# Products of zeros in the waits of TensorE: a four-layer transformer stack on one core

## The chip, the core and the metric

The kernel runs on one core of a Trainium2 chip. The metric is the device time of one execution in microseconds (us). TensorE multiplies matrices into PSUM (eight banks of 512 fp32 columns), VectorE (DVE) and ScalarE (ACT) do most elementwise work, GpSimd (POOL) some of it, and SyncE (SP) issues most DMA transfers. TensorE's clock has two levels, 2.4 and 1.2 GHz; the profile gives the granted one as a share of the full, so 1.00 and 0.50.

## What is computed

Activations `x` of 2048 tokens by 128 features go through four layers, each `x + attention(layernorm(x))` followed by `x + feed_forward(layernorm(x))`:

```python
x = x + _L0_attn_ref(_layernorm(x), ...)   # 16 heads of 8
x = x + _L0_ffn_ref(_layernorm(x), ...)    # gelu MLP 128-512-128, plus a sparse latent part, own layernorm for its router
x = x + _L1_attn_ref(_layernorm(x), ...)   # 16 heads of 8, rotary
x = x + _L1_ffn_ref(_layernorm(x), ...)    # gelu MLP 128-512-128
x = x + _L2_attn_ref(_layernorm(x), ...)   # 16 query heads of 64, 4 key heads, rotary
x = x + _L2_ffn_ref(_layernorm(x), ...)    # 8 experts, softmax gates of the best 2, own layernorm
x = x + _L3_attn_ref(_layernorm(x), ...)   # 16 heads of 8, bilinear
x = x + _L3_ffn_ref(_layernorm(x), ...)    # 8 experts, SwiGLU, best 2, own normalisation
```

## The kernel before

All activations stay in SBUF, features on the partitions and tokens along the free axis, in CH = 4 chunks of CW = 512 tokens (TT = 16 tiles of 128). The program is a row of stages. Each is one block, in which every engine has its own instruction stream; streams are ordered by semaphores alone, and all engines meet at a barrier at the end of a stage. Each engine works in its program's order, so whatever stands ahead of a wait on TensorE runs before it. An fp32 product is two instructions in the trace, an fp16 product one, each with a weight load of its own.

The stages in order, with the name that their tiles carry: `norm0a`, narrow projection and narrow attention of layer 0, `norm0f`, `ffn0`; `norm1a`, narrow projection (with rotary tables) and narrow attention, `norm1f`, `mlp1`; `norm2a`, wide projection, wide attention, `norm2f`, router 2, experts 2; `norm3a`, narrow projection and attention, `norm3f`, router 3, experts 3. The names with "a" and `norm1f` are single normalisations (`normalise`, five), the other three are double (`normalise_twice`, two outputs).

- **Normalisation** (L52, L135). TensorE forms the means of the four chunks (L93, L186), VectorE subtracts them, ScalarE squares, TensorE forms the variances (L97, L190) into bank 4. ScalarE takes the square root, VectorE the reciprocal in two halves (L125, L229). TensorE spreads each row of it over the partitions by products with `pick` (L103, L196), and VectorE multiplies (L131; L237 and L241). Between the variances and the first pick TensorE has nothing to do.
- **Narrow projection** (`project_narrow`, L256). Eight tiles (four of k, four of q) go through two banks: TensorE L341 (with rotary tables L343 too), then ScalarE's bias L361 (or VectorE L394 and L396 and GpSimd L446), ScalarE L367 and VectorE L402. After tile 0 comes the product L347 on which VectorE's chain of small steps for a common scale hangs (L408 to L420). Tile n waits for tile n-2 to be taken, so the third tile waits for that chain.
- **Narrow attention** (`narrow_attention`, L465). At its end `last_y` adds up four output products (L680). The first three run early; the fourth waits for the last sums to go through DMA, reciprocal, DMA, and a multiply on VectorE (L817). `w_o` is cleared, and then 8 rows of every 32 are loaded. VectorE then adds into `x` (L821).
- **Wide attention** (`wide_attention`, L1012). At its end `sum_up` (L1190), two DMA trips, two multiplies on GpSimd (L1346), and the output product `y` (L1199).
- **MLP** (`mlp`, L1367). All weights land behind one wait, then L1411 and L1406 by turns.
- **Router** (`route`, L1445). After the weights' DMA, 16 logit tiles (L1501) are copied by VectorE (L1522 or L1524); a chain of small steps on VectorE gives the gates, and 16 transposes (L1505) turn them, which VectorE copies out in four pieces (L1560).

Of the kernel before, what the change touches and what calls it, by code (L numbers as in the profile page):

```python
# [44 lines left out]

def after(eng, sem, value):

    if not (isinstance(value, int) and value <= 0):
        eng.wait_ge(sem, value)  # L49


def normalise(nc, psum, name, src, dst, mean_w, pick, eps):  # L52
# [7 lines left out]
    with ExitStack() as ctx:  # L60
# [30 lines left out]
        def _(pe):  # L91
# [43 lines left out]
def normalise_twice(nc, psum, name, src, first, second, mean_w, pick, eps, gain, shift):  # L135
# [4 lines left out]
    with ExitStack() as ctx:  # L140
# [43 lines left out]
        def _(pe):  # L184
# [71 lines left out]
def project_narrow(nc, psum, name, xn, mean_w, wq, wk, bq, bk, turned, rope, q_dram, k_dram, heads, fresh,  # L256
                   k_first_in, q_first_in):

    with ExitStack() as ctx:
# [205 lines left out]
def narrow_attention(nc, psum, name, xn, x, ident16, q_all, k_all, v_ext, q_dram, k_dram, wv, wo, bo, bv,  # L465
# [16 lines left out]
    with ExitStack() as ctx:  # L482
# [134 lines left out]
        def _(pe):  # L617
# [104 lines left out]
            for g in range(G):  # L722
                last_y(g)
# [288 lines left out]
def wide_attention(nc, psum, name, xn, x, ident16, q_hi, q_lo, k_hi, k_lo, exp_scale, wv, wo, inv_dram):  # L1012
# [13 lines left out]
    with ExitStack() as ctx:  # L1026
# [104 lines left out]
        def _(pe):  # L1131
# [97 lines left out]
            sum_up(UNITS - 1)  # L1229
            y(UNITS - 1)  # L1230
# [136 lines left out]
def mlp(nc, psum, name, xn, w1_dram, b1_dram, w2_dram, b2_dram, x):  # L1367

    HB = 4
    with ExitStack() as ctx:  # L1370
# [28 lines left out]
        def _(pe):  # L1399
            pe.wait_ge(w_in, 16 * len(loads))  # L1400
# [44 lines left out]
def route(nc, psum, name, t, w_dram, b_dram, E, gates_t, ident, kind):  # L1445
# [6 lines left out]
    with ExitStack() as ctx:  # L1452
# [582 lines left out]
def block_stack(nc, a, out):  # L2035

    with ExitStack() as ctx:
# [7 lines left out]

        def dram(name, shape, dt=F32):
            return nc.dram_tensor(name, shape, dt).ap()
# [4 lines left out]
        def narrow_layer(n, wq, wk, bq, bk, turned, rope, heads, fresh):  # L2052
# [3 lines left out]
            with ExitStack() as first:  # L2056
                sem = stage_semaphores(nc, first, f"first{n}")
                k_first_in, q_first_in = sem("k_in"), sem("q_in")
                project_narrow(nc, psum, f"proj{n}", xn, mean_w, wq, wk, bq, bk, turned, rope, q, k, heads, fresh,
                               k_first_in, q_first_in)  # L2060
                narrow_attention(nc, psum, f"att{n}", xn, x, ident16, q_all, k_all, v_ext, q, k, a[f"l{n}_wv"],
# [3 lines left out]
        with nc.sbuf_tensor("q_all", [P, 4 * S], F16) as q_all, nc.sbuf_tensor("k_all", [P, 4 * S], F16) as k_all, \  # L2065
                nc.sbuf_tensor("v_ext", [P, TT, H, 32], F32) as v_ext:
            heads = (q_all, k_all, v_ext)
            with nc.Block() as block:
# [10 lines left out]
                def _(dve):  # L2079
                    nc.vector.memset(mean_w[:, :], 1.0 / P)  # L2080

# [5 lines left out]
            normalise(nc, psum, "norm0a", x, xn, mean_w, pick, 1e-5)  # L2087
            narrow_layer(0, a["l0_wq"], a["l0_wk"], a["l0_bq"], a["l0_bk"], None, None, heads, True)
            with nc.sbuf_tensor("router_in0", [P, S], F32) as router_in:
                normalise_twice(nc, psum, "norm0f", x, xn, router_in, mean_w, pick, 1e-5, a["l0_ln_g"], a["l0_ln_b"])  # L2090
# [4 lines left out]
            normalise(nc, psum, "norm1a", x, xn, mean_w, pick, 1e-5)  # L2095
# [3 lines left out]
            normalise(nc, psum, "norm1f", x, xn, mean_w, pick, 1e-5)  # L2099
            mlp(nc, psum, "mlp1", xn, a["l1_w1"], a["l1_b1"], a["l1_w2"], a["l1_b2"], x)  # L2100


        normalise(nc, psum, "norm2a", x, xn, mean_w, pick, 1e-5)
        with nc.sbuf_tensor("exp_scale", [P, 1], F32) as exp_scale, \
# [4 lines left out]
            wide_attention(nc, psum, "att2", xn, x, ident16, q_hi, q_lo, k_hi, k_lo, exp_scale[:, :], a["l2_wv"],  # L2109
                           a["l2_wo"], dram("inv2", (4 * CH, 4, CW)))  # L2110
        with nc.sbuf_tensor("gates2", [8, S], F32) as gates_t, nc.sbuf_tensor("expert_in2", [P, S], F32) as t:
            normalise_twice(nc, psum, "norm2f", x, xn, t, mean_w, pick, 1e-5, a["l2_gamma"], a["l2_beta"])
            route(nc, psum, "route2", t, a["l2_gate"], None, 8, gates_t, ident, "probs")
# [109 lines left out]
```

## Time and profile before

| | us |
|---|---|
| median of 3 runs | 4338.98 (4338.15 to 4343.28) |
| the profiled execution | 4338.36 |
| its span, first to last instruction | 4336.6 |
| TensorE busy | 3814.3 (88%) |
| VectorE busy | 3390.8 (78%) |
| ScalarE busy | 2661.3 (61%) |
| mean granted clock of TensorE | 0.941 |

Rows of a timeline start with the start and the duration in us, then engine, line, operation, output and inputs, and how many instructions were merged; the brackets give the engine's idle time before, and what ended it. Ends of products are modelled by the profile. "PEq L36" is the barrier.

### The profile page before, as it was taken

Reading aid. Unit: us, or ns where it says so; the run is one execution under the profiler, and the core shown is the slowest. Engines: PE = TensorE matmul, PEld = TensorE weight load, DVE = VectorE, ACT = ScalarE, POOL = GpSimd, SP = SyncE. Lnnn points to the kernel's source line nnn. Section 1 sums busy time; section 2 is a strip of 40 time slices with the busy share of each in tenths; the row PEclk is TensorE's granted clock in tenths of the full one; section 3 lists DMA queues with packets and bytes.
Section 4 is the critical chain, followed back from the end, with each engine's and each line's share of the span. In section 5 each row is a group of like instructions: output and inputs, shape, how many; then the busy total and the mean of one; then the engine's idle time right before and its main releaser. Section 6 shows DMA issues by size and latency. Waiting matters only on the chain. (4 is left out here: it accounts for less than half of the span.)

```text
span 4336.6 us, 74135 instructions
## 1 busy us (share of the span) xinstructions
PE 3814.3 (88%) x30090; PEld 1341.2 (31%) x30090; DVE 3390.8 (78%) x3555; ACT 2661.3 (61%) x4847; POOL 404.8 (9%) x315
## 2 busy tenths in 40 slices
PE   5888888688888877799999999999889788888889
PEld 2222223222222232233333333333244322222243
DVE  6999993599999537698888889898411399999455
ACT  2999996269999822245445444544433279999734
POOL 1000000100000015000000000000012200000036
PEclk6999998779999988899999999999989789999989
DMA  2000000110000011000000000000021100000021
GB/s 66 2 5 5 2 5 10 56 19 5 2 5 5 4 37 26 1 6 6 11 6 6 6 11 6 6 11 6 11 83 34 47 7 5 2 5 5 4 76 42
DMA packets 54766, 71.25 MB, mean 16 GB/s; under 512 B 20608, under 2 KB 32529, under 8 KB 53777
## 3 DMA queue, kind: packets, MB, share of 16 engines
q1 hardware_dynamic: 53856, 65.40, 5.6%
q8 instruction: 237, 3.88, 0.4%
q10 hardware_dynamic: 576, 1.18, 0.1%
q14 instruction: 97, 0.79, 0.1%
HBM read 55.41 MB, written 8.00 MB: 15 GB/s over the span
## 5 line engine op out<-in xcount | busy, mean ns | idle before, releaser
L777 DVE TENSOR_REDUCE att_tile_max<-psum 128x2 f32<-128x1024 f32 x1536 | 1745.7, 1211 | 40.6 <-PE psum L625 40.3
L761 ACT ACTIVATE att_probs<-psum 128x512 f32<-128x512 f32 x3072 | 1630.5, 597 | 113.5 <-PE psum L637 77.4
L656 PE MATMUL psum<-att_probs,v_ext 128*32 128x256 f32 x12288 | 984.8, 393 | 29.2 <-ACT att_o_sb L746 29.2
L1268 ACT ACTIVATE att_probs<-psum,exp_scale 128x512 f32<-128x512 f32 x1024 | 619.6, 688 | 574.6 <-PE psum L1165 574.6
L625 PE MATMUL psum<-k_all,q_all 24*128 24x512 f16 x3072 | 627.8, 405 | 248.6 <-DVE att_tile_max L777 186.3
L1287 DVE TENSOR_REDUCE att_tile_max<-psum 128x2 f32<-128x1024 f32 x512 | 626.9, 1224 | 188.0 <-PE psum L1146 179.1
L637 PE MATMUL psum<-q_all,k_all 26*128 26x512 f16 x3072 | 676.3, 388 | 3.7
L1316 DVE TENSOR_TENSOR att_sums<-att_sums,att_probs 128x1024 f32<-128x1024 f32 x448 | 558.7, 1250 | 22.1 <-ACT att_probs L1268 22.1
L1182 PE MATMUL psum<-att_probs,att_v_all 128*64 128x512 f32 x2048 | 495.5, 605 | 0.0
L625 PEld LDWEIGHTS psum<-k_all,q_all 24*128 24x128 f16 x3072 | 145.7, 91 | 931.8 <-DVE att_tile_max L777 841.5
L656 PEld LDWEIGHTS psum<-att_probs,v_ext 128*32 128x32 f32 x12288 | 244.8, 108 | 381.4 <-issue 314.5
L1892 PE MATMUL psum<-expert_in,moe_w 128*128 128x512 f32 (+1 forms) x512 | 255.1, 603 | 0.4 <-DMA moe_w<-in_l_w 0.4
L1146 PE MATMUL psum<-k_hi,q_hi 64*128 64x512 f16 x1024 | 202.9, 393 | 50.8 <-DVE att_tile_max L1287 42.4
L637 PEld LDWEIGHTS psum<-q_all,k_all 26*128 26x128 f16 x3072 | 188.3, 91 | 85.0 <-ACT att_probs L761 62.1
L1182 PEld LDWEIGHTS psum<-att_probs,att_v_all 128*64 128x64 f32 x2048 | 124.3, 136 | 249.9 <-issue 147.1
L1146 PE MATMUL psum<-k_hi,q_lo 64*128 64x512 f16 x1024 | 199.9, 387 | 0.0
L1146 PE MATMUL psum<-k_lo,q_hi 64*128 64x512 f16 x1024 | 199.2, 386 | 0.0
L1959 DVE TENSOR_TENSOR moe_gated<-psum,moe_gate 128x512 f32<-128x512 f32 x64 | 44.0, 687 | 198.3 <-PE psum L1876 186.6
L1876 PE MATMUL psum<-moe_hidden,moe_w 128*128 128x512 f32 x384 | 195.5, 592 | 0.3 <-DVE moe_gated L1959 0.3
L1161 PE MATMUL psum<-q_hi,k_hi 64*128 64x512 f16 x1024 | 194.9, 377 | 0.0
L1165 PE MATMUL psum<-att_m_rows,att_row_unit 64*128 64x512 f16 x1024 | 194.7, 377 | 0.0
L1161 PE MATMUL psum<-q_hi,k_lo 64*128 64x512 f16 x1024 | 194.7, 377 | 0.0
(319 smaller groups left out, 2868.7 us busy)
## 6 DMA issues: line engine op xcount, KB each, us to landing
moe_gate<-gates_dram SPq DMA_DIRECT2D x64, 256.0 KB, 3.3
att_inverse_all<-inv SPq DMA_DIRECT2D x64, 128.0 KB, 2.9
moe_w<-in_l_w SPq DMA_DIRECT2D x24, 256.0 KB, 5.7
k_all<-k SPq DMA_DIRECT2D x36, 96.0 KB
q_all<-q SPq DMA_DIRECT2D x36, 96.0 KB
k<-proj_parts SPq DMA_DIRECT2D x12, 256.0 KB, 2.1
q<-proj_parts SPq DMA_DIRECT2D x12, 256.0 KB, 2.5
att_inverse_all<-inv SPq DMA_DIRECT2D x36, 64.0 KB
```

The lines of the kernel that those rows point to most:

```text
L625: mm = nc.tensor.matmul(psum[:, 2 * (n % 2) + j - j0, :], q_all[rows, g * S + c * CW + qt * P:g * S + c * CW + qt * P + P], k_all[rows, g ...
L637: nc.tensor.matmul(psum[:, bank(("score", s, j)), :], k_all[rows, g * S + kt * P:g * S + kt * P + P], q_all[rows, g * S + c * CW:g * S + c ...
L656: mm = nc.tensor.matmul(psum[32 * j:32 * j + 32, O_BANK, at], v_ext[:, kt, 4 * g + j, :], probs[:, 4 * (s % SLOTS) + j, at], start=kt == 0 ...
L761: nc.scalar.activation(probs[:, 4 * (s % SLOTS) + j, :], psum[:, bank(("score", s, j)), :], ACT.Exp, scale=float(8 ** -0.5) / HALF_SCALE * ...
L777: nc.vector.tensor_reduce(tile_max[:, (p // TT) % 2, j0:j0 + 2, i // CH, i % CH], psum[:, 2 * (n % 2):2 * (n % 2) + 2, :], AX.X, ALU.max). ...
L1146: mm = nc.tensor.matmul(psum[:, j % 2, :], q[rows, 2 * g + j // 2, c * CW + qt * P:c * CW + qt * P + P], key_at(key, g, j, kc * CW, CW), s ...
L1161: nc.tensor.matmul(psum[:, bank(("score", s, j)), :], key_at(key, g, j, kt * P, P), q[rows, 2 * g + j // 2, c * CW:c * CW + CW], start=k = ...
L1182: mm = nc.tensor.matmul(psum[at:at + 64, O_BANK + j // 2, :], v_all[:, kt, 64 * g:64 * g + 64], probs[:, 4 * (s % SLOTS) + j, :], start=kt ...
L1268: nc.scalar.activation(probs[:, 4 * (s % SLOTS) + j, :], psum[:, bank(("score", s, j)), :], ACT.Exp, scale=exp_scale).then_inc(ring_taken, 1)
L1287: nc.vector.tensor_reduce(tile_max[:, (p // TT) % 2, j0:j0 + 2, i // CH, i % CH], psum[:, 0:2, :], AX.X, ALU.max).then_inc(max_taken, 1)
L1316: nc.vector.tensor_tensor(sums[:, u % 2, j:j + 2, :], before, probs[:, at:at + 2, :], ALU.add).then_inc(dve_added, 1)
L1892: nc.tensor.matmul(psum[:, k % 4, :], w1[:, e, j * P:(j + 1) * P], t[:, bass.ds(c * CW, CW)], start=True, stop=True).then_inc(h_ready, 1)
```

## The change

A new class `Filler` holds one fp16 tile of zeros, 128 x 512, cleared once by VectorE in the first stage. `products(bank, n)` issues n products of it with itself into a PSUM bank, without a semaphore; nobody reads them, and what is written to that bank afterwards overwrites them. They are put in at these places, always on TensorE's stream:

- both normalisations: 18 behind the variances, ahead of the waits for the picks (8 places)
- narrow projection: 24 ahead of the third tile's wait (3 places)
- narrow attention: 16 ahead of the last output product's wait (3 places)
- wide attention: 40 behind the last sums, after a wait for the last maximum to be taken (long past by then), ahead of the last `y`
- MLP of layer 1: 12 ahead of the wait for the weights
- routers: 10 ahead of the wait for the weights; 36 ahead of the wait for the gates, after a new wait for the last logits to be copied (2 places each)

That is 408 products. Everything else in the diff hands the object through.

```diff
+class Filler:
+    def __init__(self, nc, ctx, psum):
+        self.nc, self.psum = nc, psum
+        self.zeros = ctx.enter_context(nc.sbuf_tensor("zeros", [P, CW], F16))
+
+    def products(self, bank, n):
+        for _ in range(n):
+            self.nc.tensor.matmul(self.psum[:, bank, :], self.zeros[:, 0:P], self.zeros[:, :], start=True, stop=True)
...
-def normalise(nc, psum, name, src, dst, mean_w, pick, eps):
+def normalise(nc, psum, filler, name, src, dst, mean_w, pick, eps):
...
                 nc.tensor.matmul(psum[32 * c:32 * c + 32, VAR_BANK, :], mean_w[:, 0:32], part(squares, c),
                                  start=True, stop=True).then_inc(var_ready, 1)
+            filler.products(7, 18)
             pe.wait_ge(centred_ready, CH)
...
 (normalise_twice)
+            filler.products(7, 18)
             pe.wait_ge(centred_ready, CH)
...
 (project_narrow)
             for n, (i, c) in enumerate(tiles):
+                if n == 2:
+                    filler.products(7, 24)
                 after(pe, turned_done if rope is not None else value_ready, n - 1)
...
 (narrow_attention)
             for g in range(G):
+                if g == G - 1:
+                    filler.products(1, 16)
                 last_y(g)
...
 (wide_attention)
             sum_up(UNITS - 1)
+            pe.wait_ge(max_taken, 2 * STEPS)
+            filler.products(0, 40)
             y(UNITS - 1)
...
 (mlp)
         def _(pe):
+            filler.products(2, 12)
             pe.wait_ge(w_in, 16 * len(loads))
...
 (route)
         def _(pe):
+            filler.products(7, 10)
             pe.wait_ge(w_in, 16 * n_loads)
...
                                  stop=True).then_inc(logit_ready, 1)
+            pe.wait_ge(logit_taken, TT)
+            filler.products(0, 36)
             pe.wait_ge(gates_ready, 1)
...
 (block_stack)
+        filler = Filler(nc, ctx, psum)
...
                     nc.vector.memset(mean_w[:, :], 1.0 / P)
+                    nc.vector.memset(filler.zeros[:, :], 0.0)
```

## Rows read from the trace of the kernel before

**Rows 1.** The page: busy time by engine, and TensorE's clock in 40 slices.

```profile
PE 3814.3 (88%) x30090; PEld 1341.2 (31%) x30090; DVE 3390.8 (78%) x3555; ACT 2661.3 (61%) x4847; POOL 404.8 (9%) x315
...
PEclk6999998779999988899999999999989789999989
```

**Rows 2.** Windows of TensorE: stretch, length, busy us (instructions), clock, DMA share, GB/s.

```profile
16.80:20.80 4.00, 0.02 (x1) 0.93 0.00 0
20.80:23.60 2.80, 2.80 (x7) 0.50 0.00 0
23.70:25.90 2.20, 2.20 (x10) 1.00 0.00 0
...
1803.00:3100.00 1297.00, 1292.49 (x9093) 1.00 0.03 7
704.50:709.50 5.00, 0.12 (x1) 1.00 0.07 15
...
809.60:815.50 5.90, 5.90 (x14) 0.50 0.00 0
```

**Rows 3.** Timeline of the first normalisation's picks.

```profile
20.78 5.11 PE L103 MATMUL psum<-norm0a_scale,pick 128*128 128x256 f32 x16 [4.00 <-DVE norm0a_scale L125]
22.17 0.36 DVE L131 TENSOR_TENSOR xn<-norm0a_centred,psum 128x256 f32<-128x256 f32 x1
```

**Rows 4.** Groups by line and form: busy us, mean ns, idle before.

```profile
L131 DVE TENSOR_TENSOR xn<-norm1a_centred,psum 128x256 f32<-128x256 f32 x8 | 3.3, 414 | 2.4 <-PE psum L103 2.4
...
L237 DVE TENSOR_TENSOR xn<-norm0f_centred,psum 128x256 f32<-128x256 f32 x8 | 2.7, 404 | 0.0
```

**Rows 5.** Line L103, single normalisations' picks: who waited for it (us, times).

```profile
  DVE xn L131: 6.3, 16
```

**Rows 6.** Timeline of ends of narrow attention, layer 0.

```profile
701.78 2.84 PE L680 MATMUL psum<-att_o_sb,att_w_o 128*128 128x512 f32 x6
...
709.52 1.89 PE L680 MATMUL psum<-att_o_sb,att_w_o 128*128 128x512 f32 x2 [4.90 <-DVE att_o_sb L817]
...
713.55 1.19 PE L186 MATMUL psum<-x,mean_w 128*128 128x512 f32 x1 [2.13 <-PEq L36]
```

**Rows 7.** Timeline of the wide attention's end.

```profile
3113.03 3.51 PE L1199 MATMUL psum<-att_o_sb,att_w_o 128*128 128x512 f32 x4 [11.77 <-POOL att_o_sb L1346]
```

**Rows 8.** Timeline of narrow projections: layer 0, then layer 1 (rotary).

```profile
38.98 3.78 PE L341 MATMUL psum<-xn,proj_w 128*128 128x512 f32 x4 [4.28 <-ACT proj_value L361]
...
834.35 2.08 PE L341 MATMUL psum<-xn,proj_w 128*128 128x512 f32 x2 [4.10 <-DVE proj_by_sin L396]
...
838.17 0.75 DVE L394 SCALAR_TENSOR_TENSOR proj_by_cos<-psum,proj_b,proj_cos 128x512 f32<-128x512 f32 x1 [2.56 <-PE psum L343]
```

**Rows 9.** Timeline of the MLP's start.

```profile
1538.64 3.78 PE L1411 MATMUL psum<-xn,mlp_w 128*128 128x512 f32 x4 [5.17 <-DMA mlp_b<-in_l_b]
...
1542.83 1.13 PE L1406 MATMUL psum<-mlp_hidden,mlp_w 128*128 128x512 f32 x2 [0.41 <-ACT mlp_hidden L1427]
```

**Rows 10.** Timeline of router 2, of router 3, and transposes of `ffn0`.

```profile
3142.88 0.33 SPq L1487 DMA_DIRECT2D route_w<-in_l_gate  x1
...
3144.50 6.99 PE L1501 MATMUL psum<-route_w,expert_in 128*128 128x8 f32 x32 [3.46 <-DMA route_w<-in_l_gate]
...
3159.70 3.57 PE L1505 MATMUL psum<-ident,route_gates 128*8 128x128 f32 x16 [8.21 <-DVE route_gates L1556]
...
4131.62 1.66 PE L1501 MATMUL psum<-route_w,expert_in 128*128 128x8 f32 x7 [4.25 <-DMA route_b<-in_l_gate_b]
...
4145.89 3.58 PE L1505 MATMUL psum<-ident,route_gates 128*8 128x128 f32 x16 [7.27 <-DVE route_gates L1556]
...
786.79 1.94 PE L1683 MATMUL psum<-ident,ffn_gates 128*64 128x128 f32 x16
```

**Rows 11.** Windows of TensorE, as rows 2: means and variances of norm0f, norm2a.

```profile
713.50:721.30 7.80, 7.66 (x16) 0.80 0.02 0
1570.60:1576.80 6.20, 6.13 (x16) 1.00 0.00 0
```

More of the change, by code:

```diff
@@ L132, in _, with normalise_twice @@
                                             ALU.mult).then_inc(unit_ready, 1)
-def normalise_twice(nc, psum, name, src, first, second, mean_w, pick, eps, gain, shift):
+def normalise_twice(nc, psum, filler, name, src, first, second, mean_w, pick, eps, gain, shift):
     H = CW // 2
@@ L1364, in _, with mlp @@
             add_y(UNITS - 1)
-def mlp(nc, psum, name, xn, w1_dram, b1_dram, w2_dram, b2_dram, x):
+def mlp(nc, psum, filler, name, xn, w1_dram, b1_dram, w2_dram, b2_dram, x):
     HB = 4
@@ L1442, in _, with route @@
                                                ALU.add, ALU.add).then_inc(x_ready, 1)
-def route(nc, psum, name, t, w_dram, b_dram, E, gates_t, ident, kind):
+def route(nc, psum, filler, name, t, w_dram, b_dram, E, gates_t, ident, kind):
     with ExitStack() as ctx:
@@ L2086, in _ @@
                     act.wait_ge(ident_set, 1)
-            normalise(nc, psum, "norm0a", x, xn, mean_w, pick, 1e-5)
+            normalise(nc, psum, filler, "norm0a", x, xn, mean_w, pick, 1e-5)
             narrow_layer(0, a["l0_wq"], a["l0_wk"], a["l0_bq"], a["l0_bk"], None, None, heads, True)
             with nc.sbuf_tensor("router_in0", [P, S], F32) as router_in:
-                normalise_twice(nc, psum, "norm0f", x, xn, router_in, mean_w, pick, 1e-5, a["l0_ln_g"], a["l0_ln_b"])
+                normalise_twice(nc, psum, filler, "norm0f", x, xn, router_in, mean_w, pick, 1e-5, a["l0_ln_g"], a["l0_ln_b"])
                 latent_and_mlp(nc, psum, "ffn0", xn, router_in, x, ident, a["l0_router"], a["l0_router_b"], a["l0_w1"],
                                a["l0_w2"], a["l0_u_t"], a["l0_u"], a["l0_v"], a["l0_gamma"])
-            normalise(nc, psum, "norm1a", x, xn, mean_w, pick, 1e-5)
+            normalise(nc, psum, filler, "norm1a", x, xn, mean_w, pick, 1e-5)
             narrow_layer(1, a["l1_wq"], a["l1_wk"], a["l1_bq"], a["l1_bk"],
@@ L2098, in block_stack @@
                          (a["l1_cos"], a["l1_sin"]), heads, False)
-            normalise(nc, psum, "norm1f", x, xn, mean_w, pick, 1e-5)
-            mlp(nc, psum, "mlp1", xn, a["l1_w1"], a["l1_b1"], a["l1_w2"], a["l1_b2"], x)
-        normalise(nc, psum, "norm2a", x, xn, mean_w, pick, 1e-5)
+            normalise(nc, psum, filler, "norm1f", x, xn, mean_w, pick, 1e-5)
+            mlp(nc, psum, filler, "mlp1", xn, a["l1_w1"], a["l1_b1"], a["l1_w2"], a["l1_b2"], x)
+        normalise(nc, psum, filler, "norm2a", x, xn, mean_w, pick, 1e-5)
         with nc.sbuf_tensor("exp_scale", [P, 1], F32) as exp_scale, \
@@ L2119, in block_stack @@
                 nc.sbuf_tensor("v_ext3", [P, TT, H, 32], F32) as v_ext:
-            normalise(nc, psum, "norm3a", x, xn, mean_w, pick, 1e-5)
+            normalise(nc, psum, filler, "norm3a", x, xn, mean_w, pick, 1e-5)
             narrow_layer(3, a["l3_wq"], a["identity"], a["zero_col"], a["zero_col"], None, None, (q_all, k_all, v_ext),
@@ L2123, in block_stack @@
         with nc.sbuf_tensor("gates3", [8, S], F32) as gates_t, nc.sbuf_tensor("expert_in3", [P, S], F32) as t:
-            normalise_twice(nc, psum, "norm3f", x, xn, t, mean_w, pick, 1e-5, a["l3_norm"], None)
-            route(nc, psum, "route3", t, a["l3_gate"], a["l3_gate_b"], 8, gates_t, ident, "logits")
+            normalise_twice(nc, psum, filler, "norm3f", x, xn, t, mean_w, pick, 1e-5, a["l3_norm"], None)
+            route(nc, psum, filler, "route3", t, a["l3_gate"], a["l3_gate_b"], 8, gates_t, ident, "logits")
             experts(nc, psum, "moe3", t, xn, gates_t, dram("gates3_dram", (8, S)), a["l3_w1"], a["l3_b1"], a["l3_w2"],
```

16 lines of the change are left out of this document (8 added, 8 removed).

## The prediction

> **What bounds the kernel now.** I read the page first. TensorE is busy for 88% of the span, and the clock line shows where it ran slower: 9 in most slices, 6 to 8 in those that hold a stage boundary [rows 1]. So two questions: is TensorE the bound, and at which clock? The windows view answers the second. In the body of the wide attention (1803 to 3100 us) the clock is 1.00 [rows 2], and the nines of the page stand for the narrow ones' bodies: nothing can be gained there, and they are most of the time. The change touches only the short stages between, where TensorE waits for another engine or a DMA. There one pattern repeats. TensorE idles 4.00 us in a normalisation, its clock falls to half in that time, and the 16 "pick" products behind run at half until it returns [rows 2, 3]. Only part of that reaches the end of the stage: what counts is the wait of VectorE for those products. So I took, place by place, the idle time before TensorE's next product, the clock behind it, and who waits.
>
> **The price of one filler product** is not in the trace: fp16, 512 columns, all 128 rows and columns, with its own weight load. The nearest row is half of a pick product (fp32, 256 columns), which has a larger weight load, hidden beside the stream: 10 in 2.20 us at full clock are 0.22 us each, 14 in 5.90 us at half clock 0.42 [rows 2]. I take 0.22 and 0.42. A weight load that isn't hidden would add about 0.1 us; I see no sign of it. The memset of the zeros lies on VectorE before the first data arrive: nothing.
>
> **Normalisations, 18 products, eight places.** At full clock 18 x 0.22 = 4.0 us, as long as the gap of 4.00 us. The clock is full when they start (0.93 over the gap: it fell at its end) and they keep TensorE busy, so the picks run at full clock. In the five single normalisations VectorE waited 6.3 us in sum for picks [rows 5], 2.4 of it in norm1a, where the clock stayed low for nearly 6 us [rows 2, 4]. With picks at full clock a piece costs 0.43 us against VectorE's 0.41 (414 ns), so all of it goes: **-6.3 us**. An overrun up to about 1 us is free, since the first multiply started 1.4 us after the first pick, behind the second reciprocal [rows 3]. In the three double normalisations VectorE's idle time before its multiplies is 0.0 [rows 4]: **0**.
>
> **Narrow attentions' ends, 16 products, three places.** 16 x 0.22 = 3.5 us in a gap of 4.90 us. The last output product then takes 1.0 us instead of 1.89 (the other two ends look alike) [rows 6]: 3 x 0.9 = **-2.6 us**. Next TensorE idles 2.1 us for the barrier and meets the mean products. In norm0f that stage began at half clock (0.80 over it) [rows 11]; I leave it so at all three (see the rivals).
>
> **Wide attention's end, 40 products.** 8.8 us in a gap of 11.77 us; 3 us idle remain, in which the clock may fall. The output product took 3.51 us at half clock [rows 7] and would take 1.8. I take half of the saving: **-0.8 us** (0 to -1.7).
>
> **Narrow projections, 24 products, three places.** 24 x 0.22 = 5.3 us in gaps of 4.28 us (plain, two places) and 4.10 us (rotary) [rows 8]: an overrun of 1 us even at full clock. In the two plain ones the stream before is short and starts cold, so up to 2 us of it is at half clock: the third tile starts 1 to 2 us late, but takes 1.0 us instead of about 2 (four products in 3.78), so ScalarE gets it as late or up to 1 us later. Together -0.3 to +1.0 us each; I take **+0.5 us** for both. In the one with rotary tables the clock was full before the gap, the tile is twice as long, and VectorE waited 2.56 us for it at half clock [rows 8]. 1.0 us late and 2.1 us shorter: **-1.2 us**.
>
> **MLP, 12 products.** They start with the stage, 4 of the gap's 5.17 us before the last weights. At half clock 5.0 us, an overrun of 1 us; but TensorE leaves the normalisation warm, so about 3 us. The first four instructions took 3.78 us, and the first hidden product started 4.2 us after them [rows 9]; at full clock 0.85 + 1.28 (table load) + 0.7 + gaps, 3.1 us: **-1.1 us** (-2 to +1).
>
> **Routers, 10 and 36 products, two places.** The 10 start with the stage (3142.9 us), 1.6 us before the weights in router 2; in router 3, whose gap is 0.8 us longer and whose stage starts earlier in it, some 3 us. They take 2.2 us at full and 4.2 at half clock: 0.6 to 2.6 us late in the first, 0 to 1.2 in the second. The logits behind took 6.99 us at half clock [rows 10], bound by weight loads; at full clock 3.5, of which I expect two thirds. Net **-2.5 us** for both. The 36 need 7.9 us at full clock, and the gaps are 8.21 and 7.27 us [rows 10], but they mostly start at half clock. It came back after 2.9 us of work in norm0a and 5.9 us in norm1a [rows 2], which makes them 9.2 to 10.8 us: 1 to 2.8 us late, and 2 to 3.7. I take **+4.8 us** for both. The transposes behind then run at full clock, 1.94 us for 16 as in the first feed-forward stage, where they follow dense products, against 3.57 in the router [rows 10]. VectorE's copies behind them limit that to 1.0 us each: **-2.0 us**. (The Trainium skill, TensorE: Matmul & The Clock Gate, Part 4, says that the full clock doesn't engage for transposes, since they don't count as busy in the same way. By that the -2.0 would be 0 and the sum -9.2; the 1.94 us speak against it for a clock that is already up.)
>
> **The sum**: -6.3 - 2.6 - 0.8 + 0.5 - 1.2 - 1.1 - 2.5 + 4.8 - 2.0 = -11.2 us. The profiled execution took 4338.4 us (span 4336.6), 0.6 below the median of the runs: 4338.98 - 11.2 = 4327.8, so **4328 us**. Each boundary's clock falls and returns at times that shift from execution to execution (the three runs differ by 5 us), which alone is worth 3 us either way.
>
> **The rivals.**
> *The clock is carried further.* If the fillers also hold it across the 2.1 us and more behind an attention, the mean stage of the next normalisation starts at full clock. That stage took 6.2 us where the clock was full throughout, 7.8 us in norm0f [rows 11]. Four attention ends x 1.6 us = -6.4: **4321 us**. Against it: in the profile a single short output product before such a pause didn't keep the clock [rows 6, 7]. 12%. The Trainium skill (TensorE: Matmul & The Clock Gate, "Why this matters for your kernels") advises short pauses between bursts so that the clock stays; by that rule this rival is the case. No row here has fillers before such a pause.
> *The overruns eat the saving.* Projections and routers are late by their worst ends (+2.0 for the plain projections, +6.5 for the 36 products), the logits gain 1 us instead of 2.5, and the picks save 0.7 us a place (3.5), as where the clock came back soonest. Then -3.5 - 2.6 - 0.8 + 2.0 - 1.2 - 1.1 - 1.0 + 6.5 - 2.0 = -3.7 us: **4335 us**, within the measurement. 26%.
> *Slower: products of zeros don't count as work.* Then the clock falls during the fillers, which run at 0.42 us. Gaps of 4.0, 4.3, 4.9, 11.8 and 8 us meet 7.6, 10.1, 6.7, 16.8 and 15.1 us: 5 x 2.6 (single normalisations, after the 1 us of slack) + 2 x 5.8 + 5 (projections) + 3 x 1.8 + 5 (attentions) + 6.9 + 7.8 (routers) + 4 (the products ahead of routers and MLP) = +59 us: **4398 us**. It decides once the clock falls within the first half of a filler. Against it: the attentions' output products have three quarters of their rows zero (`w_o` is cleared and 8 of 32 rows loaded), and the clock held through them (the six products took 2.84 us) and the 5 us behind [rows 2, 6]. 4%.
>
> **How the numbers follow.** Forecast 58% (its own range 4322 to 4333), the carried clock 12%, the eaten saving 26%, zeros that don't count 4%. The range of 8 in 10 is **4318 to 4338**: it takes in the forecast and nearly all of the two cases beside it. A change under 0.2% (8.7 us, 4330.3 to 4347.7) is what a measurement here hardly tells from none. Of the forecast 48 of 58 lie below 4330, and all of the carried clock: faster 60%. The other 10, and 23 of the eaten saving: within 33%. Its last 3 (overruns beyond those priced) and the zeros: slower 7%.
>
> **What would show it.** Right: picks of 3.5 us in all normalisations, no wait of VectorE before L131's counterpart, clock 1.00 over the gaps, products every 0.22 us. Late starts of at most 3 us for router transposes and third projection tiles. Wrong: products spaced over 0.25 us, a filler with clock 0.50 for longer than 6 us, or a body of an attention that differs at all.

## The result, and the profile after

The changed kernel takes **4317.09 us** (median of 5 runs, 4314.58 to 4317.5) against 4338.82 us before (4337.75 to 4343.28, 5 runs): ratio 0.9947, 95% interval 0.9933 to 0.9962. That is 21.7 us less (16 to 29 by the interval), where 11.2 were forecast. The time lies 0.9 us below the lower end of the range.

The page of the changed kernel, as [rows 1]:

```profile
PE 3872.2 (90%) x30498; PEld 1357.0 (31%) x30498; DVE 3387.8 (79%) x3556; ACT 2660.5 (62%) x4847; POOL 405.8 (9%) x315
...
PEclk7999999879999998899999999999999889999999
```

TensorE is busy for 58 us more (408 products of zeros) and the kernel is faster. The mean clock is 0.954 where it was 0.941. The windows of norm0a's filler and picks, and of norm0f's means and variances, which answer to [rows 2, 11]. Here the columns are stretch and length, then busy us (instructions) of TensorE, of its weight loads, of VectorE, ScalarE and GpSimd, then clock, DMA share and GB/s:

```profile
15.96:20.00 4.04, 4.04 (x19) 1.66 (x19) 1.88 (x2) 1.97 (x2) 0.00 (x0) 1.00 0.00 0
20.02:23.70 3.68, 3.67 (x16) 2.93 (x16) 3.68 (x8) 0.00 (x0) 0.00 (x0) 1.00 0.00 0
710.85:718.60 7.75, 7.75 (x16) 2.41 (x16) 2.84 (x6) 2.52 (x4) 0.00 (x0) 0.78 0.02 0
```

The clock stays at 1.00 through filler and picks, and it still falls behind an attention, as forecast. The picks of norm1a and what VectorE does with them, before the change and then after it (timeline):

```profile
809.59 6.63 PE L103 MATMUL psum<-norm1a_scale,pick 128*128 128x256 f32 x16 [4.00 <-DVE norm1a_scale L125]
810.98 0.36 DVE L131 TENSOR_TENSOR xn<-norm1a_centred,psum 128x256 f32<-128x256 f32 x1
811.67 0.42 DVE L131 TENSOR_TENSOR xn<-norm1a_centred,psum 128x256 f32<-128x256 f32 x1 [0.34 <-PE psum L103]
812.53 0.42 DVE L131 TENSOR_TENSOR xn<-norm1a_centred,psum 128x256 f32<-128x256 f32 x1 [0.43 <-PE psum L103]
...
815.84 0.85 DVE L131 TENSOR_TENSOR xn<-norm1a_centred,psum 128x256 f32<-128x256 f32 x2 [0.33 <-PE psum L103]
```

```profile
807.44 3.69 PE L116 MATMUL psum<-norm1a_scale,pick 128*128 128x256 f32 x16
808.82 2.77 DVE L144 TENSOR_TENSOR xn<-norm1a_centred,psum 128x256 f32<-128x256 f32 x8
```

Before, the eight multiplies lasted from 810.98 to 816.69 us, 5.71 us; now they last 2.77. The waits between them were only 2.4 us of that [rows 4]. The other 0.5 us is that multiplies which wait for nothing follow each other every 0.35 us (2.77 / 8), though each is 0.41 long. Before and after, the last multiply ends 0.46 us behind the last pick (816.69 against 816.22, 811.59 against 811.13), and so it is in all five stages of both kernels: the multiplies end when the picks let them, at either clock. The groups by line and form, as [rows 4]:

```profile
L251 DVE TENSOR_TENSOR xn<-norm0f_centred,psum 128x256 f32<-128x256 f32 x8 | 2.8, 411 | 0.0
L144 DVE TENSOR_TENSOR xn<-norm1a_centred,psum 128x256 f32<-128x256 f32 x8 | 2.8, 408 | 0.0
```

Single and double stages now look alike, and no wait for a pick is left in the single ones, which answers to [rows 5] too.

The other places (timeline of TensorE, columns as [rows 3]): a narrow attention's end and the wide one's, which answer to [rows 6, 7]; the rotary projection and the MLP, which answer to [rows 8, 9]; the two routers, which answer to [rows 10].

```profile
702.39 3.62 PE L55 MATMUL psum<-zeros 128*128 128x512 f16 x16
707.59 1.13 PE L696 MATMUL psum<-att_o_sb,att_w_o 128*128 128x512 f32 x2 [1.58 <-DVE att_o_sb L835]
710.85 5.37 PE L199 MATMUL psum<-x,mean_w 128*128 128x512 f32 x8 [2.13 <-PEq L36]
...
3097.73 3.43 PE L1217 MATMUL psum<-att_o_sb,att_w_o 128*128 128x512 f32 x4 [2.96 <-POOL att_o_sb L1366]
```

```profile
824.94 5.34 PE L55 MATMUL psum<-zeros 128*128 128x512 f16 x24
830.12 1.02 PE L357 MATMUL psum<-xn,proj_w 128*128 128x512 f32 x2
...
1527.15 1.98 PE L1432 MATMUL psum<-xn,mlp_w 128*128 128x512 f32 x4 [1.06 <-DMA mlp_b<-in_l_b]
```

```profile
3127.55 4.01 PE L55 MATMUL psum<-zeros 128*128 128x512 f16 x10 [2.85 <-PEq L36]
3131.38 3.73 PE L1523 MATMUL psum<-route_w,expert_in 128*128 128x8 f32 x32
3135.36 9.34 PE L55 MATMUL psum<-zeros 128*128 128x512 f16 x36 [0.26 <-DVE route_logits L1546]
3144.54 1.91 PE L1529 MATMUL psum<-ident,route_gates 128*8 128x128 f32 x16
...
4111.76 4.58 PE L1523 MATMUL psum<-route_w,expert_in 128*128 128x8 f32 x32 [0.63 <-DMA route_b<-in_l_gate_b]
...
4126.67 1.91 PE L1529 MATMUL psum<-ident,route_gates 128*8 128x128 f32 x16
```

Sixteen products take 3.62 us and 24 take 5.34: the price of 0.22 us holds. In the routers 36 take 9.34 us and, in router 3, 10.2, since they meet half clock on the way: an overrun, as forecast.

**Stage lengths.** This table carries most of what follows. A stage lasts from the first instruction that names one of its tiles to the first of the next stage; lengths are sums over the stages of a kind, in the profiled execution of each kernel, in us. The experiments are told below.

| kernel | 5 single norm. | 3 double norm. | 3 narrow att. | 3 narrow proj. | MLP | wide proj. | 2 routers |
|---|---|---|---|---|---|---|---|
| before | 94.59 | 70.86 | 1969.23 | 100.36 | 35.94 | 101.59 | 44.84 |
| changed | 83.00 | 70.59 | 1965.92 | 98.88 | 34.88 | 100.52 | 43.32 |
| e1_single | 85.31 | 71.74 | 1966.31 | 97.54 | 35.87 | 99.71 | 45.03 |
| e2_rest | 93.38 | 70.43 | 1962.43 | 97.39 | 34.91 | 100.34 | 43.38 |
| e3_rows8 | 98.06 | 73.96 | 1966.70 | 106.73 | 37.42 | 99.97 | 60.47 |
| e4_carry | 81.37 | 65.48 | 1967.33 | 98.95 | 34.78 | 100.20 | 43.42 |
| e5_double | 95.76 | 70.89 | 1966.82 | 99.08 | 38.25 | 100.53 | 45.29 |
| e6_routers | 96.53 | 71.54 | 1967.39 | 98.39 | 36.07 | 101.57 | 47.25 |
| e7_ends | 95.62 | 70.49 | 1964.02 | 98.21 | 37.05 | 99.99 | 44.97 |
| e8_full | 83.49 | 65.49 | 1966.38 | 97.54 | 35.06 | 96.77 | 43.36 |
| e9_no_double | 83.84 | 73.33 | 1965.17 | 97.93 | 36.20 | 101.95 | 42.67 |
| e10_no_proj | 79.90 | 68.88 | 1966.26 | 98.42 | 35.10 | 100.19 | 42.61 |
| e11_trim | 83.38 | 65.49 | 1966.13 | 95.87 | 34.99 | 96.60 | 39.88 |
| e12_half | 84.80 | 70.11 | 1965.59 | 98.53 | 36.22 | 100.94 | 47.44 |

Three things are to be seen. The single normalisations fall into groups: 93.4 to 96.5 us without products, 79.9 to 85.3 with them (and 98.1 in e3, with low ones). The three narrow attentions don't: before happens to have the longest of all, and e5, with nothing changed in them, is 2.4 us shorter. And the same places differ by 1 to 5 us from kernel to kernel where nothing in them was changed. Each row is one execution, and not always a typical one: those of e1, e2, e5, e7 and e10 were the fastest of their kernels (e2's 8.3 us below its median), those of e6 and e9 the slowest.

### The profile page after: what moved, and what is told of

Same layout as the page of the kernel before. It is cut to its first block and busy times, and to the rows that moved or that the text cites. A ratio compares the mean times of both kernels' runs of the same rounds, so it can differ in the third digit from the quotient of the medians.

```text
span 4315.3 us, 74952 instructions
## 1 busy us (share of the span) xinstructions
PE 3872.2 (90%) x30498; PEld 1357.0 (31%) x30498; DVE 3387.8 (79%) x3556; ACT 2660.5 (62%) x4847; POOL 405.8 (9%) x315
## 5 line engine op out<-in xcount | busy, mean ns | idle before, releaser
L1179 PE MATMUL psum<-q_lo,k_hi 64*128 64x512 f16 x1024 | 194.5, 376 | 0.0
```

The lines of the kernel that those rows point to most:

```text
L1179: nc.tensor.matmul(psum[:, bank(("score", s, j)), :], key_at(key, g, j, kt * P, P), q[rows, 2 * g + j // 2, c * CW:c * CW + CW], start=k = ...
```

## The experiments

The theory after the result: TensorE's clock holds through filled waits, the picks' term was taken too small, and most of the rest is the clock at the boundaries. The rivals: the surplus is of other places, or the warm clock is carried into stages that hold no products. All times are medians of the runs; each ratio is against the kernel before on the same chip (median 4338.8 us beside the first four, 4340.6 beside the next four, 4339.1 beside the last four).

### e1_single and e2_rest: the single normalisations alone, and everything but them

```diff
 e1_single: all calls of filler.products removed but this one in normalise
+            filler.products(7, 18)
 e2_rest: all kept, but in normalise
-            filler.products(7, 18)
```

> Only the 18 products in each of the five single normalisations; all other places as in the kernel before. Nothing of the computation is left out. Theory A (the picks' term was mis-sized): with picks at full clock VectorE's eight multiplies run back to back, from first pick to last multiply 4.15 us in all five places as in the changed kernel, against 5.57, 7.09, 6.66, 5.54 and 5.61 us before. That is -9.7 us, so 4329 us (before 4338.8). Theory B (the forecast's own term): only VectorE's idle time of 6.3 us goes, 4332.5 us, and the rest of the gain seen in the changed kernel is of other places. Theory C (the clock is carried on into the stages behind, as the narrow projection and the wide one): more than the picks, 4325 us or less, with projections of layers 0 to 3 shorter by 0.5 to 1 us each although they hold no products of their own.

> The changed kernel without the 18 products in the five single normalisations; the double ones, projections, attention ends, MLP and routers keep theirs. Nothing of the computation is left out. Theory A: 4317.1 + 9.7 = 4327 us, about -12 us against before. Theory B: 4317.1 + 6.3 = 4323.5 us. If the parts are not additive (a clock held in one place that helps the next) e1 and e2 together save less or more than the changed kernel's 21.7 us; if additive, within 3 us of it.

**Measured:** e1 4324.39 us, ratio 0.9966 (0.9954 to 0.9978); e2 4330.36 us, 0.9978 (0.9968 to 0.9987). The two savings, 14.4 and 8.5 us, add up to 22.9, against 21.7 for the whole change: the parts are additive within the scatter. In e1 the time from first pick to last multiply is 4.15 us in all five stages, as theory A says, and in e2 5.6 to 6.7. Theory B's 6.3 us for these products lies outside e1's interval (9.5 to 20 us), and its 4323.5 us outside e2's (4325 to 4333). The two profiled executions, e1's and the one before, lie 17.2 us apart; the single normalisations show 9.3 of it (94.59 to 85.31). Much of the rest lies in stages without products, where theory C would have it: projections, MLP and wide projection are together 4.8 us shorter than before. But e5, e6 and e7, without any product in single normalisations, have narrow projections 1.3 to 2.2 us shorter too, and e1's are 1.0 us below the mean of those three. A carried clock behind a single normalisation is thus not shown beyond about 1 us.

### e3_rows8: the same products, 8 rows high

```diff
-self.nc.tensor.matmul(self.psum[:, bank, :], self.zeros[:, 0:P], self.zeros[:, :], start=True, stop=True)
+self.nc.tensor.matmul(self.psum[:, bank, :], self.zeros[0:8, 0:P], self.zeros[0:8, :], start=True, stop=True)
```

> The changed kernel with each of its 408 products reduced to a contraction over 8 rows instead of 128 (same 512 columns, so TensorE is busy as long). Nothing of the computation is left out. Theory D (an issued product of any height holds the clock, busy time is what counts): 4317 us, clock 1.00 over the gaps, picks 3.7 us. Theory E (the height of the product counts for the clock): the clock falls inside the products, which then take 0.42 us each; 18 take up to 7.6 us in a gap of 4.0 us, 24 up to 10.1 in 4.3, 16 up to 6.7 in 4.9, 36 up to 15.1 in about 7.7. That is slower than before, up to 4398 us; since the first few of each run still have the full clock, rather 4360 to 4385 us.

**Measured:** 4366.87 us, ratio 1.0062 (1.0049 to 1.0076): **slower than before** by 28 us, theory E. Windows of the first filler and its picks (columns as in the changed kernel's windows above):

```profile
16.43:21.53 5.10, 5.10 (x20) 1.81 (x19) 2.93 (x2) 1.97 (x2) 0.00 (x0) 0.78 0.00 0
21.46:27.25 5.79, 5.79 (x17) 4.60 (x16) 3.21 (x8) 0.00 (x0) 0.00 (x0) 0.60 0.00 0
```

TensorE is as busy as with the full products, and its clock falls all the same, first in the filler (0.78) and then through the picks (0.60). The routers pay most: 60.5 us against 43.3. So being busy isn't enough to hold the clock here; the height of the product counts. Zeros are no hindrance: the full-height products are of zeros too (no run has others). e3 also has every new wait and every product of the changed kernel, so neither these waits nor the mere order of the instructions brought the gain.

### e4_carry: products up to the barrier

```diff
                 if g == G - 1:
-                    filler.products(1, 16)
+                    filler.products(1, 22)
                 last_y(g)
+            filler.products(1, 5)
...
-            filler.products(0, 40)
+            filler.products(0, 50)
             y(UNITS - 1)
+            filler.products(0, 6)
```

> The changed kernel with more products at the ends of the attentions: 22 instead of 16 ahead of the last output product of the narrow ones and 5 behind it, 50 instead of 40 ahead of the wide one's and 6 behind it. So the idle time before the output product falls from 1.6 us (wide 3.0) to about 0.3, and that before the next mean product from 2.1 us (wide 2.8) to about 1. Nothing of the computation is left out. Theory F (the clock can be carried over the barrier): the mean and variance stage of norm0f, norm1f, norm2f and norm3f starts at full clock, 6.2 us instead of 7.3 to 8.4, so -4 to -6 us against the changed kernel: 4311 to 4313 us. Theory G (the pause at the barrier is enough for the clock to fall, as after the changed kernel's 16 and 40): no gain, 4316 to 4318 us.

**Measured:** 4311.85 us, ratio 0.9933 (0.9919 to 0.9946), 5.2 us below the changed kernel. Timeline of the same end as above:

```profile
702.02 4.91 PE L55 MATMUL psum<-zeros 128*128 128x512 f16 x22
707.11 1.12 PE L696 MATMUL psum<-att_o_sb,att_w_o 128*128 128x512 f32 x2 [0.17 <-DVE att_o_sb L836]
708.07 1.24 PE L55 MATMUL psum<-zeros 128*128 128x512 f16 x5
710.62 3.67 PE L199 MATMUL psum<-x,mean_w 128*128 128x512 f32 x8 [1.31 <-PEq L36]
```

The eight mean products take 3.67 us instead of 5.37, and the whole stretch of means and variances ran at clock 1.00 behind all four attentions. This is theory F, and the forecast's rival of the carried clock: right as a mechanism, but the change as made seldom reaches it. Behind layer 0's attention its pauses of 1.58 and 2.13 us, with 1.13 us of work between, cost the clock; 0.17 and 1.31 us don't. The longer pauses don't always cost it. Six kernels (the changed one, e2, e7, e9, e10, e12) have the 16 and 40 products at these ends; in their profiles the clock held over the means and variances behind 2 of 24 ends, both in e10. One of them, behind layer 1's attention, in e10:

```profile
1501.87 1.12 PE L694 MATMUL psum<-att_o_sb,att_w_o 128*128 128x512 f32 x2 [1.47 <-DVE att_o_sb L833]
1505.11 3.67 PE L105 MATMUL psum<-x,mean_w 128*128 128x512 f32 x8 [2.11 <-PEq L36]
```

With the longer fillers (e4, and e8 and e11 below) it held behind 12 of 12. In e4 itself the wide end's last product still met half clock for a part, with 2.47 us left idle before it.

### e5_double, e6_routers, e7_ends: one kind of place each

```diff
 all calls of filler.products removed, but
 e5_double, in normalise_twice:
+            filler.products(7, 18)
 e6_routers:
+            filler.products(7, 10)
+            filler.products(0, 36)
 e7_ends:
+                    filler.products(1, 16)
+            filler.products(0, 40)
```

> Only the 18 products in each of the three double normalisations; nothing of the computation is left out. Theory A (VectorE, not the picks, bounds these stages): their stages stay at 23.5 to 23.8 us, from first pick to last multiply 10.4 us as before, and the time stays at 4338.8 us (4336 to 4341). Theory C (a stage that leaves TensorE at full clock speeds up the one behind it, whatever waits in it): the feed-forward stage and the routers behind become shorter by about 1 us each, 4335 to 4336 us. It is also a second look at the stages that hold no product: if the narrow attentions are again 0.7 to 2.9 us shorter than in the profile of the kernel before, at an unchanged total, then those differences are scatter from execution to execution and no gain of the change.

> Only the 10 and 36 products in the two routers; nothing of the computation is left out. The forecast's own terms: -2.5 (logits) +4.8 (36 products late) -2.0 (transposes) = +0.3 us, so 4339 us. Theory J (the 36 start at full clock, take 7.9 us and fit): the stages of the changed kernel were 21.24 and 22.09 us against 22.20 and 22.64, -1.5 us for both, 4337.3 us. Here the normalisation ahead holds no products, so the first 10 may start at half clock and the rest with them: up to +2 us more.

> Only the 16 products at each of the three narrow attentions' ends and the 40 at the wide one's; nothing of the computation is left out. The forecast's terms: 3 x 0.9 + 0.8 = -3.4 us, 4335.4 us. Theory K (the output product at full clock is 0.76 us shorter, and of the wide one nothing is gained, 3.43 against 3.51 us): -2.4 us, 4336.4 us. If the gain is 5 us or more, the attentions' ends give more than their last product.

**Measured:** e5 4338.56 us, ratio 0.9996 (0.9987 to 1.0005): no difference, theory A. Its three narrow attentions are 2.4 us shorter than in the profile of before, at an unchanged time: so much is scatter. e6 4336.09 us, 0.9985 (0.9976 to 0.9994); e7 4334.58 us, 0.9985 (0.9976 to 0.9994): both faster, by 3 to 10 us, e6 by more than either theory gave it. e7's 6.0 us by the medians are more than the 3.4 and 2.4 us of its two theories, though its interval takes in the 3.4; more than the last products' gain isn't shown. Yet in e6's profiled execution, the slowest of its eleven, the routers are longer than before (47.25 against 44.84 us). Timeline of its router 3:

```profile
4128.86 2.32 PE L55 MATMUL psum<-zeros 128*128 128x512 f16 x10 [1.39 <-PEq L36]
4132.43 6.27 PE L1515 MATMUL psum<-route_w,expert_in 128*128 128x8 f32 x32 [1.25 <-DMA route_b<-in_l_gate_b]
4138.96 10.17 PE L55 MATMUL psum<-zeros 128*128 128x512 f16 x36 [0.26 <-DVE route_logits L1540]
4148.97 1.91 PE L1521 MATMUL psum<-ident,route_gates 128*8 128x128 f32 x16
```

The logits took 6.27 us here and 4.58 in the changed kernel, with the router's code the same. The normalisation ahead holds no products in e6; but e2, which has them, took 5.27. The eleven runs of e6 lie between 4328.6 and 4339.6 us. How much the routers' products give on average (1.5 us by the changed kernel's stages, 3 to 10 by e6's runs) stays open.

### e9_no_double and e10_no_proj: one kind of place left out

```diff
 e9_no_double, in normalise_twice:
-            filler.products(7, 18)
 e10_no_proj:
-                if n == 2:
-                    filler.products(7, 24)
```

> The changed kernel without the 18 products in the three double normalisations; nothing of the computation is left out. Theory A (they are worth nothing, as they were by themselves): 4317 us, stages of the double normalisations and routers as in the changed kernel. Theory N (they pay in the stage behind: TensorE enters the router at full clock, so its 10 and 36 products run sooner at full clock): routers 22.9 and 24.3 us, as where only the routers hold products, instead of 21.24 and 22.09: +3 to +4 us, 4320 to 4321 us.

> The changed kernel without the 24 products in each of the three narrow projections; nothing of the computation is left out. The forecast's terms: +0.5 for the two plain ones and -1.2 for the rotary one, so without them +0.7, 4317.8 us. Theory O (the overrun and the faster third tile cancel in all three: with normalisations alone filled the projections took 28.67, 39.44 and 29.44 us, with their own products too 28.72, 40.42 and 29.74): -1.3 to 0 us, 4316 to 4317 us.

**Measured:** e9 4319.3 us (4307.63 to 4321.82), ratio 0.9945 (0.9932 to 0.9959); e10 4321.42 us (4315.51 to 4321.98), 0.9958 (0.9944 to 0.9971). Neither can be told from the changed kernel: the intervals overlap. Theory N stays open: of e9's routers, 42.67 us together, router 3 took 24.42 us, as N gives it, and router 2 18.25, the shortest seen. There the clock was 1.00 through all 36 products:

```profile
3138.13 7.94 PE L55 MATMUL psum<-zeros 128*128 128x512 f16 x36 [0.26 <-DVE route_logits L1545]
```

The transposes began 8.21 us behind the logits, as in the kernel before: at full clock the 36 fit. In e10 the projections took 98.42 us against 98.88, as theory O says, but the median is 4 us higher. What the 24 products are worth stays open, and even their sign.

### e12_half: half the filler

```diff
 in normalise
-            filler.products(7, 18)
+            filler.products(7, 9)
```

> The changed kernel with 9 instead of 18 products in the five single normalisations, so that TensorE works 2 us of the gap and idles 2 us before the first pick; nothing of the computation is left out. Theory R (half the gap is enough for the clock to hold): first pick to last multiply 4.15 us in all five, 4317 us. Theory S (the clock falls whenever a pause of about 2 us follows, as at the barrier behind the attentions): 5.5 to 7.1 us as without products in most of the five, 4323 to 4327 us.

**Measured:** 4322.06 us (4316.89 to 4327.52), ratio 0.9958 (0.9944 to 0.9971). Timeline of norm0a:

```profile
16.65 2.12 PE L55 MATMUL psum<-zeros 128*128 128x512 f16 x9
20.72 3.69 PE L116 MATMUL psum<-norm0a_scale,pick 128*128 128x256 f32 x16 [1.95 <-DVE norm0a_scale L138]
```

A pause of 1.95 us behind 2.12 us of products leaves the clock up: the picks take 3.69 us, and first pick to last multiply is 4.15 us in all five. Theory R holds for these stages. The time doesn't show it: the median is 5.0 us above the changed kernel's, the routers, unchanged, took 47.44 us in this profile instead of 43.32, and the two intervals overlap.

### e8_full and e11_trim: products in every wait, and a shorter filler in the routers

```diff
 e8_full: e4_carry, and
 (project_narrow, at the start)
+            filler.products(7, 10 if rope is None else 20)
 (latent_and_mlp, at the start)
+            filler.products(7, 20)
 (experts, at the start)
+            filler.products(7, 10)
 (project_wide, at the start, and ahead of weights_ready)
+            filler.products(7, 32)
+            filler.products(7, 20)
 (mlp)
-            filler.products(2, 12)
+            filler.products(2, 16)
 e11_trim: e8_full, and in route
-            filler.products(0, 36)
+            filler.products(0, 24)
```

> The kernel with the longer ends of attention (22 and 5, 50 and 6) and products also at the start of stages that hold none so far: 10 (plain) or 20 (rotary) ahead of the narrow projections' weights, 20 ahead of the router's weights in the feed-forward stage of layer 0, 32 and 20 in the two waits of the wide projection, 10 ahead of the experts' first product, and 16 instead of 12 in the MLP. Nothing of the computation is left out. Theory L (each first product after such a wait is on the path and becomes as short as at full clock): wide projection -3 us (its six first products 3.8 us at half clock, its first tiles another 1.5), feed-forward stage -2 to -4, narrow projections -0.8 each, experts -1 to -3 each: 4298 to 4304 us. Theory M (behind these waits the end of the stage is set by VectorE, ScalarE or a DMA, as in the double normalisations): within 3 us of 4311.9.

> The kernel with products in every wait, but 24 instead of 36 in the routers' second wait; nothing of the computation is left out. There 36 took 10.6 us in both routers, in gaps of 8.2 and 7.3 us. Theory P (the overrun is paid): 24 take 5.3 to 8.0 us, so the transposes start 2.4 and 3.3 us less late, and the time falls by 3 to 5 us to 4296 to 4298 us. Theory Q (what is saved is given back, since TensorE idles behind the 24 and the transposes run at half clock): 4300 us, transposes 3.57 us.

**Measured:** e8 4300.68 us, ratio 0.9908 (0.9893 to 0.9923); e11 **4294.54 us**, 0.9895 (0.988 to 0.991), 44.5 us below the kernel before and 22.5 below the changed one. Timeline of e8, start of the feed-forward stage of layer 0 and of the wide projection, and then the same of the changed kernel:

```profile
734.00 5.79 PE L55 MATMUL psum<-zeros 128*128 128x512 f16 x20 [3.33 <-PEq L36]
739.63 3.68 PE L1687 MATMUL psum<-ffn_w,router_in 128*128 128x64 f32 x32
...
1574.47 2.39 PE L943 MATMUL psum<-proj_squares,mean_w 128*128 128x512 f32 x6 [1.33 <-ACT proj_squares L958]
```

```profile
738.82 7.09 PE L1681 MATMUL psum<-ffn_w,router_in 128*128 128x64 f32 x32 [7.27 <-DMA ffn_b<-in_l_router_b]
...
1581.04 4.43 PE L940 MATMUL psum<-proj_squares,mean_w 128*128 128x512 f32 x6 [9.05 <-ACT proj_squares L954]
```

Both are nearly twice as fast. The wide projection is 3.8 us shorter than in the changed kernel and 3.4 shorter than in e4, of which e8 is the extension. The feed-forward stage took 54.83 us, and in e11 57.07, against 59.69 in the changed kernel; but e4, with no products there either, had 57.88. Against e4 it is 3.1 and 0.8 us, and counted from the start of the stage these logits end 1.7 and 1.3 us sooner. Theory L, with the feed-forward stage's share uncertain. The routers of e11 show what the 36 cost, here router 3:

```profile
4093.34 4.26 PE L1528 MATMUL psum<-route_w,expert_in 128*128 128x8 f32 x32 [0.63 <-DMA route_b<-in_l_gate_b]
4097.86 7.97 PE L55 MATMUL psum<-zeros 128*128 128x512 f16 x24 [0.26 <-DVE route_logits L1553]
4105.67 1.91 PE L1534 MATMUL psum<-ident,route_gates 128*8 128x128 f32 x16
```

Even 24 take 7.97 us, and the transposes still run at full clock. The two routers are 3.5 us shorter than in e8 (39.88 against 43.36), theory P. In time e11 is 6.1 us below e8, with overlapping intervals; of it the stages bear out the 3.5.

## Why the prediction was wrong, point by point

| term | forecast | stages, changed against before | alone on the chip |
|---|---|---|---|
| five single normalisations | -6.3 | -11.6, of it -9.7 from first pick to end | -14.4 (e1) |
| double normalisations | 0 | -0.3 | no difference (e5) |
| narrow ends | -2.6 | -2.4 | |
| wide end | -0.8 | -0.1 | about -6 with the narrow ends (e7) |
| narrow projections | +0.5 - 1.2 | -1.5 | |
| MLP | -1.1 | -1.1 | |
| routers | +0.3 | -1.5 | about -4.5 (e6) |

**The step that failed is "with picks at full clock a piece costs 0.43 us against VectorE's 0.41 (414 ns), so all of it goes: -6.3 us".** The mechanism was right: picks in 3.69 us in all five stages, no wait of VectorE left. The size was off: the term was taken too small. From first pick to last multiply the five took 5.57, 7.09, 6.66, 5.54 and 5.61 us, 30.47 in sum, and take 4.15 each, 20.75: -9.7. The idle time of 6.3 us [rows 5] leaves out 2.7 us, because waiting multiplies also lose their overlap (eight cover 3.31 us then and 2.77 otherwise); 0.4 us in gaps too short to be counted there; and 0.3 us by which norm2a's first multiply began later. Right was to price the picks themselves. The last multiply ends 0.46 us behind the last pick at either clock, so the stage gains what the 16 picks lose: they took 5.11, 6.63, 6.20, 5.08 and 5.15 us, 28.17 in sum, and take 18.45. The prediction had such a row, 5.11 us in norm0a [rows 3], beside its own 3.5 for picks at full clock. That waits cost overlap stood there too: the double normalisations' eight multiplies showed 2.7 us of busy time at idle 0.0 and the single ones 3.3 [rows 4].

And the profile of before was a little on the short side at this place: in e2, e5, e6 and e7, also without products there, the same sum is 31.1 to 31.4 us. Against them the place is worth 10.5 us (31.3 on average to 20.75). The whole of the five stages gives 12 (95.2 us on average in those four and before, 83.0 in the changed kernel), but the means and variances stand ahead of the products. What the stages gained beyond the 9.7, 1.9 us, is there, mostly in norm0a and norm3a, which start at half clock and got the full one back sooner this time. norm0a comes before every product of the change, so its share is chance.

This step explains 3.4 of the 10 us that the profiles show beyond the forecast (4336.6 to 4315.3 us). The means and variances are another 1.9, the routers 1.8, the projections 0.8, and some 3 lie in stages without products; the wide end gave 0.7 less than forecast. The near agreement of several other terms has luck in it, as the next paragraphs say.

**The routers' terms** were each within 0.9 us, and their sum is a small difference of large ones. From the start of the stage to the end of the logits: -1.0 and -2.4 us (forecast -2.5 for both). The 36 products: from the end of the logits to the transposes 9.4 and 10.3 us instead of 8.2 and 7.3, +4.3 (forecast +4.8). The transposes and what follows: -1.2 each (forecast -1.0). Net -1.5, not +0.3. By the Trainium skill (TensorE: Matmul & The Clock Gate, Part 4) the full clock doesn't engage for transposes; here 16 took 1.91 us behind products and 3.57 without [rows 10]. Where the clock is already up they run with it, and the measurement decides.

**The ends**: the last narrow output product at full clock brings the mean products 0.76, 0.71 and 0.95 us sooner, where 0.9 each were forecast. The wide one gained nothing, since the 2.96 us that were left idle were enough for the clock to fall (3.43 us against 3.51 [rows 7]).

**The MLP** came out as forecast, -1.1 us, and its mean over the profiles with 12 products is 1.3 below that over those without; but either group spreads over 1.4 us and more (34.8 to 36.2, and 35.9 to 38.3), so a single pair could have shown nothing. The rotary projection, too, seems to have done so, -1.05 us for -1.2. But there the profile of before was on the long side: 41.46 us, where e1, e5, e6, e7 and e10, also without products there, show 38.6 to 39.7 and the changed kernel 40.42. Its -1.2 rested on an unlucky row, and isn't confirmed: on average those five, at 39.3 us, are shorter than the changed kernel, e2, e4, e9 and e12 (39.9), which have the 24 products and nothing else in that stage.

**The rest**, some 3 us (wide projection 1.1, attentions ahead of their ends 1.3, experts 0.8), lies where no products were put, and is of the size by which these stages differ between kernels that leave them alone. Whether a part of it is the change's isn't settled. The prediction took a body that differs at all as a sign against it; bodies of unchanged code differ by 1 to 4 us between these profiles (the wide one, where it has the 40 products at its end, 1429.4 to 1433.5 us), so that sign was no sign.

**The rivals.** Carried clock: not in the changed kernel's profile (clock 0.78, 7.75 us behind layer 0's attention), by chance at two ends of e10, and shown by e4, 5.2 us by the medians where 6.4 were given. The Trainium skill (TensorE: Matmul & The Clock Gate, "Why this matters for your kernels") advises to keep pauses between bursts short. The trace agrees with the advice, but the length of a pause doesn't settle the outcome here: 2.1 us with another 1.5 to 1.7 us shortly before cost the clock behind 16 narrow ends and left it behind 2, and 1.95 us behind 2.12 us of full products left it in five of five (e12). Eaten saving: refuted, though the 36 did overrun. Zeros that don't count as work: refuted for products of full height, and e3 shows what it would have looked like, at +28 us where the rival gave +59: over all 408 low products the clock was 0.74 (0.95 over the full ones), down to 0.50 in the routers, and 1.00 in some others.

**The range** missed by 0.9 us. The only case that it held for a larger gain was the carried clock, whose 4321 us is nearer to the result than the forecast's 4328, but by luck: in the changed kernel that mechanism doesn't act. A larger term for the picks wasn't among the cases, and all terms rested on one profile. Twenty-seven runs of the kernel before spread over 9.4 us (4336.4 to 4345.8), and e9's five over 14.

## What to carry to other kernels

Where TensorE waits a few microseconds between bursts, products of full height into a free bank can hold its clock, even products of zeros, and half the gap was enough in one such place; low products did harm. If the consumer ends a fixed time behind the producer, price such a change by what the producer's stream gets shorter, and not by the consumer's idle time. Look at more than one profile where the clock decides, since the same code met either clock at the same place. And fill the waits ahead of a stage's first products before those whose stage is bound by another engine: against e4 the wide projection stage gave 3.4 us and the feed-forward one 0.8 to 3.1, the double normalisations' 18 products nothing.

## What was not expected of the hardware

- 408 products over 8 rows kept TensorE as busy as 408 over 128 rows, and lost the clock: 0.78 in a filler where the full ones had 1.00, and +28 us in the whole against the kernel before.
- Sixteen fp32 transposes take 1.91 us behind products and 3.57 us at half clock.
- VectorE's multiplies of 0.41 us follow each other every 0.35 us when none waits (eight in 2.77 us), and cost 0.42 us each besides their wait otherwise.
- Pauses of 1.5 to 1.7 and 2.1 us with 1.1 us of work between cost the clock behind 16 of 18 narrow attentions and left it behind 2.
- The same code took 18.25 to 22.9 us (router 2 with 36 products) from one kernel's profile to another, by how much of it met half clock.
